# A graph attention layer: three of sixteen heads weighed on ScalarE in place of VectorE

**Trace summary.** One profiled execution on the slowest core, in us unless ns is written; L12 is line 12 of the kernel. 1 busy time (PEld: TensorE's weight loads), 2 busy tenths in 40 slices (PEclk: granted clock), 3 DMA queues, 4 the chain that ended last, 5 costly groups with the idle time before them and its releaser, 6 DMA issues.

```text
span 1308.8 us, 18044 instructions
## 1 busy us (share of the span) xinstructions
PE 1066.0 (81%) x6888; PEld 717.9 (55%) x6888; DVE 925.4 (71%) x1387; ACT 377.4 (29%) x441; POOL 848.2 (65%) x476
## 2 busy tenths in 40 slices
PE   2369999999999500494599999999999999988793
PEld 1146666666666300494356666666665656655561
DVE  5885665555665670792578888889889898878672
ACT  1264445544455020002422222221222211211122
POOL 4298877877777045001747888888888888876611
PEclk9579999999999755597799999999999999999897
DMA  7079988888886400772947788888888888888511
GB/s 290 0 261 356 343 316 313 327 317 315 318 311 240 162 9 15 265 257 43 291 141 243 259 281 279 276 281 281 297 284 294 305 277 294 284 286 267 179 40 64
DMA packets 91092, 316.15 MB, mean 242 GB/s; under 512 B 14583, under 2 KB 31479, under 8 KB 86932
## 3 DMA queue, kind: packets, MB, share of 16 engines
q0 software_dynamic: 49376, 171.33, 39.7%
q1 hardware_dynamic: 37044, 126.96, 27.3%
q10 hardware_dynamic: 4608, 17.04, 3.2%
HBM read 271.26 MB, written 51.71 MB: 247 GB/s over the span
## 4 chain that ended last, share of the span: by engine, by line
PE 27%; DVE 12%; issue 6%; ACT 2%; DMA 2%; POOL 2%; DVEq 1%; POOLq 0%; SPq 0%
PE z_ps L1184 15%; PE accT L1162 11%; DVE near L1063 7%; DVE y L1082 2%; DVE y L1077 2%; DMA near<-seq_scratch,rec 1%; ACT hT_hi L1213 1%; PE z_ps L1178 1%; ACT near L1201 1%; DVEq L1089 1%; DVE stats L1088 1%; POOL near L976 1%; POOL out_dram L993 0%; DMA b_two<-in_L_gnn_b_out_dram 0%; DVE mv L1090 0%
## 5 line engine op out<-in xcount | busy, mean ns | idle before, releaser
L976 POOL DMA_INDIRECT near<-seq_scratch,rec x271 | 380.7, 1405 | 102.6 <-issue 71.8
L1162 PE MATMUL accT<-identf,near 128*128 128x128 f32 x2168 | 288.6, 277 | 65.8 <-DVE near L1063 64.4
L170 POOL TENSOR_TENSOR numbered<-adj_in,number 128x4096 f32<-128x4096 f32 x32 | 285.2, 8916 | 71.9 <-DVE cand L281 66.0
L1162 PEld LDWEIGHTS accT<-identf,near 128*128 128x128 f32 x2168 | 251.9, 142 | 136.3 <-DVE near L1063 97.2
L1063 DVE TENSOR_TENSOR near<-near,weight 128x1024 f32<-128x1024 f32 x271 | 322.8, 1219 | 1.1
L230 PE MATMUL seq_ps<-w_hi,xT_hi 128*128 128x352 f16 x768 | 236.8, 318 | 34.2 <-DVE w_lo L266 34.2
L230 PE MATMUL seq_ps<-w_lo,xT_hi 128*128 128x352 f16 x768 | 236.8, 317 | 0.0
L1184 PE MATMUL z_ps<-w_out_hi,hT_hi 128*128 128x512 f16 x512 | 195.7, 382 | 0.0
L1184 PE MATMUL z_ps<-w_out_lo,hT_hi 128*128 128x512 f16 x512 | 194.9, 381 | 0.0
L233 PE MATMUL seq_ps<-w_hi,xT_lo 128*128 128x352 f16 x768 | 159.1, 317 | 0.0
L281 DVE MAX8 cand<-numbered 128x8 f32<-128x1024 f32 x128 | 147.1, 1211 | 0.1
(11 more groups left out here) (176 smaller groups left out, 1091.9 us busy)
## 6 DMA issues: line engine op xcount, KB each, us to landing
adj_in<-in_adj_dram SPq DMA_DIRECT2D x32, 2048.0 KB, 9.2
seq_scratch<-wa_tmp SPq DMA_DIRECT2D x32, 520.0 KB, 10.1
seq_scratch<-seq ACTq DMA_DIRECT2D x32, 520.0 KB, 6.8
xin<-in_x_dram SPq DMA_DIRECT2D x32, 512.0 KB, 6.7
values<-seq_scratch SPq DMA_DIRECT2D x4, 4096.0 KB, 13.8
near<-seq_scratch,rec POOLq DMA_INDIRECT x271, 5.9
w<-in_L_gnn_W_seq_dram SPq DMA_DIRECT2D x8, 512.0 KB, 9.2
w_out_sb<-in_L_gnn_W_out_dram SPq DMA_DIRECT2D x1, 4096.0 KB, 13.3
```

Source lines behind the costliest of these rows:

```text
L170: pool.tensor_tensor(numbered[:, par, :], adj_in[:, par, :], number[:, :], ALU.mult).then_inc(is_numbered, 1)
L976: pool.indirect_dma_start(near[:, ring(i, s), :], None, seq_d, bass.IndirectOffsetOnAxis(ap=rec[:, TILES[i], s:s + 1].bitcast(U32), axis=0 ...
L1162: mm = pe.matmul(accT[:, par, c, :], near[:, ring(i, s), c * P:(c + 1) * P], identf[:, :], start=(s == 0 and c % 4 == 0), stop=(s == COUNT ...
```

**Old kernel.**

- median of 3 runs: 1306.65 us (1306.53 to 1309.17)
- profiled execution: 1310.55 us, span 1308.8 us
- busy in the span: PE 1066.0, PEld 717.9, DVE 925.4, ACT 377.4, POOL 848.2 us
- busy from 660 us on (649 us): PE 591.94, DVE 530.61, ACT 143.16, POOL 469.35 us
- chain that ended last: PE 27%, DVE 12%, issue 6%, ACT 2%, DMA 2%, POOL 2%

**Computes.**

```python
seq = (x @ W_seq).reshape(N, H, DH)
score1 = jnp.einsum('nhd,d->hn', seq, a1)
score2 = jnp.einsum('nhd,d->hn', seq, a2)
scores = leaky_relu(score1[:, :, None] + score2[:, None, :], 0.2)
attn = softmax(scores + (1.0 - adj)[None] * MASK_VAL, axis=-1)
hidden = jnp.einsum('hij,jhd->ihd', attn, seq).reshape(N, D_IN)
y = x + elu(hidden @ W_out + b_out)
out = (y - mean(y)) / sqrt(var(y) + 1e-5)      # over the features
```

**Patch.** VectorE weighs heads 0 to 12 of each slot in one instruction; ScalarE weighs heads 13 to 15 with three instructions of 64 elements a row, in place. The transposes of a slot wait for both. ScalarE's list, formerly five steps a tile, is now laid out by slots, the old steps between them.

```diff
+    DVE_HEADS = 13
...
             def weigh(i, s):
-                rows = near[:, ring(i, s), 0:D].rearrange("p (h d) -> p h d", h=HEADS)
+                rows = near[:, ring(i, s), 0:DVE_HEADS * DH].rearrange("p (h d) -> p h d", h=DVE_HEADS)
...
                 dve.tensor_tensor(rows, rows,
-                                  weight[:, i % 2, s, :].rearrange("p (h o) -> p h o", o=1).broadcast_to([P, HEADS, DH]),
+                                  weight[:, i % 2, s, 0:DVE_HEADS].rearrange("p (h o) -> p h o", o=1
+                                                                            ).broadcast_to([P, DVE_HEADS, DH]),
                                   ALU.mult).then_inc(weighted, 1)
...
                 pe.wait_ge(weighted, n + 1)
+                pe.wait_ge(act_weighted, n + 1)
...
+            def weigh(i, s):
+                if s == 0:
+                    act.wait_ge(weight_ready, 3 * i + 3)
+                for h in range(DVE_HEADS, HEADS):
+                    part = near[:, ring(i, s), h * DH:(h + 1) * DH]
+                    m = act.activation(part, part, ACT.Copy, scale=weight[:, i % 2, s, h:h + 1])
+                m.then_inc(act_weighted, 1)
...
             for i in range(NT):
-                if i >= 1:
-                    high(i - 1)
-                if i >= 2:
-                    read(i - 2, 1)
-                if i >= 4:
-                    finish(i - 4)
-                if i >= 1:
-                    read(i - 1, 0)
-                if i + 1 < NT:
-                    exponent(i + 1)
+                K = COUNT[i]
+                for s in range(K):
+                    if s == K - 1 and i + 1 < NT:
+                        exponent(i + 1)
+                    weigh(i, s)
+                    if s == 0 and i >= 1:
+                        high(i - 1)
+                    if s == 1 and i >= 2:
+                        read(i - 2, 1)
+                    if s == min(2, K - 2) and i >= 4:
+                        finish(i - 4)
+                    if s == max(1, K // 2) and i >= 1:
+                        read(i - 1, 0)
```

More of the change, by code:

```diff
@@ L939, in gather_and_finish @@
         weighted = sem("weighted")
+        act_weighted = sem("act_weighted")
         slot_turned = sem("slot_turned")
```

**Estimate beforehand.** TensorE was taken to set the pace of the fused stage at few slots per tile, with VectorE sharing it from ten slots; 1306.65 - 9 (gain) + 14 (stalls) = about 1311 us, range 1300 to 1320 us.

**Effect.** About level: a run takes 0.33% more time than it did.

The changed kernel takes 1310.63 us (median of 15 runs, 1309.38 to 1312.89) against 1306.46 us before (15 runs): ratio 1.0033, 95% interval 1.0021 to 1.0044. It is slower by about 4 us. Its profiled execution took 1310.79 us with a span of 1309.1 us, close to its median. The profiled execution of the kernel before was a long one among its runs (1310.55 us), so the two spans, 1309.1 and 1308.8 us, hide the difference; the stretches inside them do not.

What follows compares the result with a forecast made beforehand.

Steps and rivals of the forecast that it cites:

- Odd tiles lose, even ones do not: Fused stage, mid-tile: ScalarE's read of half the projection stalls TensorE about 1.0 us in 15 odd-count tiles; even ones lose nothing.
- The gain of 9 us: Fused stage: shorter VectorE weighing saves 5 us in six ten- or eleven-slot tiles, about 2 in four larger, 2 in smaller.
- The 0.8 us a tile: Tiles of ten or eleven slots: four weighings after each tile boundary, each about 0.21 us shorter, can gain 0.85 us.
- strongest way to the other side: ScalarE's weighings pipelined, mid-tile stalls under 0.4 us, gathers' issue freed: about 1299 us; faster by over 0.2% had 0.25.
- 14 us of loss: Fused stage: mid-tile stalls on ScalarE in 15 of 32 tiles, those with odd slot counts, about 1.0 us each.
- The total: Whole kernel: about 1311 us, range 1300 to 1320; slower by over 0.2% given 0.57.

**Why the prediction was right in its cause and its total, and wrong in two sizes.**

**The main cause.** The kernel got slower (1310.63 against 1306.46 us) because ScalarE, which now has to weigh every slot before TensorE may transpose it, works through its list in order, and in the middle of each tile that list makes it stop and wait for half of a projection that TensorE is still computing. In tiles with an odd number of slots nothing more has been weighed when the half is done: ScalarE first reads it for 1.1 us, then weighs for 0.8 us, and TensorE idles 0.90 us of that in a tile of seven slots and 1.12 us in one of nine. That loss, 15.5 us up to the last tile of 11 slots when measured alone, outweighs the 11.8 us that the shorter weighing on VectorE gives in the same tiles. Moving that one read a slot later in odd tiles, and nothing else, took the kernel to 1295.43 us, 1% below the kernel before. That shows the cause: the tiles of 5, 7, 9 and 11 slots became 0.88, 1.09, 1.30 and 1.31 us shorter, those of even count kept their length up to 10 slots. The reverse test agrees: with the read put one slot too early in even tiles, those of 6 and 8 slots grew by 3.75 and 2.16 us, of which 1.97 us are the wait itself.

**Odd tiles lose, even ones do not: right.** The prediction read a stall of 1.1 us off a tile of eleven slots and put about 1.0 us on each of 15 odd tiles, 14 us in all, by taking the read from the trace and estimating 0.2 to 0.25 us for each small weighing. Three of them took 0.82 us with starts 0.24 us apart. With all heads left on VectorE and only ScalarE's new order and work kept (on a spare tile), tiles of 5, 7, 9 and 11 slots lost 0.88, 1.09, 1.30 and 1.30 us, 15.5 us up to the last tile of 11 slots, and the kernel took 1326.61 us, 19 us more than before. So the stalls came out a little above their price, 15.5 us, nearly all of it in 13 of the 15 tiles. About 3 us more were lost where the prediction looked for nothing: at the start of the fused stage, which took 29.64 us from the first exponentials to the end of the first five-slot tile, against 26.55 us before.

**The gain of 9 us: the step that was mis-sized.** The prediction allowed the tiles of ten and eleven slots 0.85 us each, the four larger ones about 2 us together and the smaller ones about 2, because TensorE's rows showed at most 5.6 us of idle time for VectorE ahead of 1000 us, where the smaller ones lie. With VectorE's weighing cut to 13 heads and the other three left unweighed, the kernel took 1288.65 us: a gain of 18.9 us, twice the forecast. The 0.8 us a tile was right for 10 and 11 slots, but the tiles of 8 and 9 slots gained 0.80 us as well, 7.0 us for nine of them. The idle column understates such waits. This is an eight-slot tile of the kernel before:

```profile
851.36 1.46 PE L1184 MATMUL z_ps<-w_out_hi,hT_lo 128*128 128x512 f16 x6
853.36 1.09 PE L1162 MATMUL accT<-identf,near 128*128 128x128 f32 x8 [0.54 <-DVE near L1063]
```

A projection matmul is shown with 0.38 us while the next starts 0.22 us after it, so the shown end covers part of a gap. By these starts the six matmuls would have let the transposes begin at about 852.66, an estimate: TensorE waits 0.70 us there and not 0.54, and 0.80 us could be won.

**The last tiles: a gain that the prediction only mentioned.** In the profiles the five last tiles took 136.7 us before, 133.2 after and 128.2 with VectorE's 13 heads alone. The prediction gave the four large ones 2 us and named faster gathers only as its strongest way to the other side. Gathers did get faster: GpSimd issues one in 0.99 us while VectorE rests and in up to 1.97 us while it weighs, and with 13 heads alone the mean from 1000 to 1136 us fell from 1450 to 1310 ns. That this made the gain is not shown. In the last tiles VectorE waited 21.0 us for gathers before and 20.6 us with 13 heads alone, and 5.3 of the 8.5 us that were won lie in the tile of 12 slots, which the old kernel also ran in 24.65 us, with all 16 heads on VectorE, when only its buffer clears were moved. The Trainium skill (SBUF — State Buffer, section Who interferes with whom) says that a VectorE instruction with two inputs in SBUF contends with a GpSimd instruction that reads SBUF; by that rule the weighing, which has two, would contend with the gather, which takes its row numbers from SBUF. The trace agrees in the main: the gathers of about 1.97 us from 1000 to 1270 us all lie for at least half of their time under VectorE instructions with two such inputs, and one at 1137.87 us, under the split of `accT`, which takes one input from PSUM, took 0.99 us. But one that started at 1024.68 us, under a weighing, took 1.00 us, and no run here varied the number of inputs.

**The total: right, in part by luck.** Forecast 14 us of loss less 9 of gain, about 5; measured alone 19 and 18.9, and together 4.2. Both terms were too small, and the errors offset each other. Up to the last tile of 11 slots the two add up (15.5 - 11.8 = 3.7 us, measured 3.5). In the five last tiles they do not: alone they shortened these tiles by 8.5 us (gain) and 1.3 us (order), together by 3.5. Why they do not was not traced. Both profiled executions of the kernel before (1310.55 and 1309.49 us) were longer than most of its runs, so part of those last differences may be theirs.

**Not seen at all.** Nine clears of ring buffers, 8.72 us of ScalarE, stood behind the first exponentials. They held up the first weighings once these were on ScalarE: with the clears moved, on top of the later read, the kernel took 1288.30 us instead of 1295.43. The same move gave the old kernel 3.7 us, so about half of the 7 us is the change's; it fits the 3 us that the start of the fused stage lost.

**What stays open.** Why the tile of 12 slots takes 29.1 and 29.4 us in the kernel before and 24 to 25 in most others: two more ring buffers brought it to 26.17 us without moving the total, and the moved clears brought it to 24.65 us, which neither buffers nor GpSimd's pace explains alone. Each of these is one profile. That the last tiles do not add up was not taken further either. Splitting the accumulator ahead of the first weighing there moved time between tiles and gained nothing (1296.22 us).

**What to carry to other kernels.**

When work that another engine waits for at every step is moved to an engine with spare time, its share of busy time (here 44%) says little; write down its list in order, and for every wait in it ask how many steps are already done when the wait begins. A wait needs one more finished step of cover than the consumer can use up before the wait and the work behind it are over, and integer divisions in the schedule decide that tile by tile. Here one slot in the place of one read was worth 15 us, and with the clears out of the way and four heads moved the same idea took the kernel from about 1306 to 1286 us.

**What the hardware showed that was not expected.**

After a single pause of TensorE, behind a stretch in which it was busy for 10.29 of 10.30 us, the granted clock fell. This was in the kernel whose read stands one slot too early in even tiles. TensorE idled for 1.97 us, and the granted clock was 0.50, the 1.2 GHz level, from 745 to 747 us, and 1.00, the 2.4 GHz level, again from 749 us on; a wait of 1.97 us thus cost a six-slot tile 3.75 us. The same happened in all four tiles of six slots and in two of the three of ten. Yet in the same kernel's five tiles of eight slots an equal pause of 1.97 us, also behind busy stretches, left the clock at 1.00, and they lost only 2.16 us; what makes the difference is not shown here. In the changed kernel the clock stayed at 1.00 from 756 to 830 us, where each tile of seven slots holds a stall of 0.90 us. The two levels are those that the Trainium skill gives (TensorE: Matmul & The Clock Gate, section What's actually happening).
